# Another placement of the next expert's weight preparation over the half-steps of a fused attention and mixture-of-experts kernel

### What is the reference?

```python
x = x + _L0_conv_ref(_ln_c(x), ...)
t = _to_tokens(x)
# _L0_ffn_ref(_ln_t(t)):
idx = jnp.argmax(probs, axis=-1)
buf = jnp.zeros((E, C, D)).at[idx, pos_safe].set(x, mode='drop')
hmid = jax.nn.relu(jnp.einsum('ecd,edf->ecf', buf, w1) + b1[:, None, :])
ybuf = jnp.einsum('ecf,efd->ecd', hmid, w2) + b2[:, None, :]
y_tok = ybuf[idx, pos_g] * (prb * kept)[:, None]
y = jnp.nan_to_num(y, nan=0.0, posinf=10000.0, neginf=-10000.0)
```

### Which lines change?

The five lists of slots are rewritten. Peaks, roundings and residues go mostly one to a half-step where some half-steps held two; the units and the bound matmuls go to other half-steps. The wait of TensorE ahead of a bound matmul is for the token rows of the next step in both cases now, and ScalarE's program finds its part by its index in the list. No operation is added or left out.

```diff
-        PEAK_SLOTS = [(0, 0), (0, 1), (0, 4), (0, 6)] + [(1, 0), (1, 1), (1, 4), (1, 4)]
-        BOUND_SLOTS = [(1, 0), (1, 6)]
-        UNIT_SLOTS = [(1, 0), (1, 1), (2, 0)]
+        PEAK_SLOTS = [(0, 0), (0, 1), (0, 2), (0, 4)] + [(0, 6), (1, 0), (1, 1), (1, 2)]
+        BOUND_SLOTS = [(0, 6), (1, 4)]
+        UNIT_SLOTS = [(0, 7), (1, 1), (1, 5)]
         UNITS = 11
-        W_SLOTS = [(1, 4), (1, 5), (1, 5), (1, 7)] + [(2, 1), (2, 1), (2, 5), (2, 5)]
-        LO_SLOTS = [(1, 6), (1, 6), (2, 0), (2, 1)] + [(2, 4), (2, 4), (2, 6), (2, 6)]
+        W_SLOTS = [(1, f) for f in (4, 5, 6, 7)] + [(2, f) for f in (0, 1, 2, 3)]
+        LO_SLOTS = [(1, 5), (1, 6), (1, 7), (2, 0)] + [(2, 1), (2, 2), (2, 4), (2, 4)]
...
-                            for n in range(2 * W_PARTS):
-                                if W_SLOTS[n] == (m % EXPERT_STEPS, f):
-                                    round_w(i * 2 + m // EXPERT_STEPS + 1, (m // EXPERT_STEPS + 1) % 2, n)
+                        if not (last and m >= EXPERT_STEPS) and (m % EXPERT_STEPS, f) in W_SLOTS:
+                            round_w(i * 2 + m // EXPERT_STEPS + 1, (m // EXPERT_STEPS + 1) % 2,
+                                    W_SLOTS.index((m % EXPERT_STEPS, f)))
...
-                            pe.wait_ge(xe_lo, i * PAIR + m + (2 if f > 2 else 1))
+                            pe.wait_ge(xe_lo, i * PAIR + m + 2)
                             bound(i * 2 + m // EXPERT_STEPS + 1, BOUND_SLOTS.index((m % EXPERT_STEPS, f)))
```

More of the change, by code:

```diff
@@ L672, in pair @@
                         hidden(s, m, f, i)
-                        if not (last and m >= EXPERT_STEPS):
-                            for n in range(2 * W_PARTS):
-                                if W_SLOTS[n] == (m % EXPERT_STEPS, f):
-                                    round_w(i * 2 + m // EXPERT_STEPS + 1, (m // EXPERT_STEPS + 1) % 2, n)
+                        if not (last and m >= EXPERT_STEPS) and (m % EXPERT_STEPS, f) in W_SLOTS:
+                            round_w(i * 2 + m // EXPERT_STEPS + 1, (m // EXPERT_STEPS + 1) % 2,
+                                    W_SLOTS.index((m % EXPERT_STEPS, f)))
                         if f == 3 and not (last and m == PAIR - 1):
```

### What did one profiled run look like?

How to read it: one execution, slowest core, us unless ns; L and a number is a source line. 1 busy time by engine, 2 the same in 40 slices (tenths; PEclk the granted TensorE clock), 3 DMA queues, 4 the chain that set the end, 5 groups by cost and what they waited for, 6 DMA issues and landing times.

```text
span 976.7 us, 16258 instructions
## 1 busy us (share of the span) xinstructions
PE 854.5 (87%) x4958; PEld 567.7 (58%) x4958; DVE 698.9 (72%) x1595; ACT 621.9 (64%) x962; POOL 246.4 (25%) x222
## 2 busy tenths in 40 slices
PE   4655568999999997999999999989999999999365
PEld 4554546888988985555555555545555555554154
DVE  5887776898888883577777777766777777655543
ACT  6887856661444452687786776865877768766233
POOL 1003007650366554011111212111111222111300
PEclk9676887999999986999999999999999999999765
DMA  6349964620232113504123043141230331000198
GB/s 180 104 117 248 232 141 154 215 79 1 88 120 75 63 54 81 145 21 141 22 85 98 6 120 86 56 115 22 84 105 20 90 110 52 6 1 21 52 384 338
DMA packets 58538, 100.90 MB, mean 103 GB/s; under 512 B 6422, under 2 KB 37194, under 8 KB 58344
## 3 DMA queue, kind: packets, MB, share of 16 engines
q1 hardware_dynamic: 38936, 50.91, 17.9%
q0 software_dynamic: 13664, 38.93, 14.0%
q10 hardware_dynamic: 5872, 10.29, 2.7%
HBM read 51.76 MB, written 53.47 MB: 108 GB/s over the span
## 4 chain that ended last, share of the span: by engine, by line
PE 70%; DMA 7%; ACT 7%; issue 6%; DVE 6%; POOL 2%; ACTq 1%; SPq 1%; DVEq 0%; POOLq 0%
PE banks L1358 24%; PE banks L1341 23%; PE banks L1177 4%; PE banks L1241 4%; DMA y_in<-token_y 4%; PE banks L1302 3%; ACT work L532 3%; DMA slot_rows<-ut,slot 2%; PE banks L1169 2%; PE banks L1371 2%; PE banks L1325 2%; POOL slot_rows L471 2%; ACT ut L532 1%; PE banks L1233 1%; PE banks L1294 1%
## 5 line engine op out<-in xcount | busy, mean ns | idle before, releaser
L1358 PE MATMUL banks<-h_hl,w_hl 128*128 128x480 f16 x1152 | 264.7, 367 | 5.2 <-DVE y L1092 4.7
L1341 PE MATMUL banks<-x_hl,w_hl 128*128 128x480 f16 x1152 | 265.7, 367 | 0.0
L635 ACT ACTIVATE h_hl<-banks,b_here,units 128x480 f16<-128x480 f32 x192 | 143.9, 750 | 130.6 <-PE banks L1341 115.1
L1083 DVE TENSOR_TENSOR h_hl<-h,h_hl 128x480 f16<-128x480 f32 x192 | 125.8, 655 | 134.3 <-ACT h L636 126.1
L482 POOL DMA_INDIRECT token_y<-y_rows,number x96 | 105.2, 1095 | 433.2 <-DVE y_rows L1110 414.1
L1358 PEld LDWEIGHTS banks<-h_hl,w_hl 128*128 128x128 f16 x1152 | 111.9, 98 | 129.1 <-issue 11.3
L1341 PEld LDWEIGHTS banks<-x_hl,w_hl 128*128 128x128 f16 x1152 | 113.0, 98 | 106.0 <-issue 1.3
L636 ACT ACTIVATE h<-banks,b_here,units 128x480 f32<-128x480 f32 x192 | 142.8, 744 | 0.0
L471 POOL DMA_INDIRECT slot_rows<-ut,slot x72 | 79.5, 1105 | 82.2 <-DVE slot L973 65.8
L1302 PE MATMUL banks<-wv,fc 128*128 128x256 f32 x288 | 74.6, 388 | 0.0
L1169 PE MATMUL banks<-ident,work 128*128 128x128 f32 x288 | 50.4, 334 | 22.1 <-DMA work<-in_x 7.9
(11 more groups left out here) (154 smaller groups left out, 1395.6 us busy)
## 6 DMA issues: line engine op xcount, KB each, us to landing
w_raw<-in_w SPq DMA_DIRECT2D x16, 1024.0 KB, 6.0
slot_rows<-ut POOLq DMA_DIRECT2D x8, 1590.0 KB, 35.3
rows<-slot_rows SPq DMA_DIRECT2D x24, 496.9 KB, 6.8
work<-in_x SPq DMA_DIRECT2D x18, 512.0 KB, 3.7
token_y<-ut POOLq DMA_DIRECT2D x6, 1536.0 KB, 7.1
y_in<-token_y SPq DMA_DIRECT2D x18, 512.0 KB, 13.1
out_dram<-planar ACTq DMA_DIRECT2D x18, 512.0 KB, 6.2
ut<-in_inv SPq DMA_DIRECT2D x18, 96.0 KB, 2.3
```

The lines of the kernel that those rows point to most:

```text
L635: act.activation(h_hl[f % 4][:, 0, :], part, ACT.Relu, bias=bias, scale=unit)
L1083: dve.tensor_tensor(part[:, 1, :], h32[f % 2][:, :], part[:, 0, :], ALU.subtract).then_inc(h_lo, 1)
L1341: last = pe.matmul(o, w1_hl[b][:, wp, u, f * P:(f + 1) * P], x_hl[m % 2][:, xp, u, :], start=n == 0, stop=n == 5)
L1358: last = pe.matmul(banks[:, 3 + u, 0:STEP], w2_hl[b][:, wp, f, u * P:(u + 1) * P], part[:, hp, :], start=f == 0 and wp + hp == 0, stop=f = ...
```

### How long did it take before?

| | |
|---|---|
| time, median of 3 | 978.5 us (978.37 to 979.37) |
| profiled execution | 978.5 us, span 976.7 us |
| TensorE matmuls busy | 854.5 us (87%) |
| VectorE busy | 698.9 us (72%) |
| ScalarE busy | 621.9 us (64%) |
| GpSimd busy | 246.4 us (25%) |
| expand groups L1341 | 265.7 us busy, 0.0 idle before |
| project groups L1358 | 264.7 us busy, 5.2 idle before, 4.7 of it until y L1092 |
| VectorE low part L1083 | 125.8 us busy, 134.3 idle before |

### What was predicted before the run?

TensorE was taken to set the pace, delayed where VectorE's copy of y is late. 13 copies at 0.58 (7.5 us) and seven at 0.25 (1.8 us) gave 978.5 + 9.3 = 987.8 us, 8 times in 10 between 983.0 and 991.5.

### Faster or slower?

The edit cost 0.6% of the run time.

The change made the kernel slower: 984.7 us (median of 4, 980.7 to 985.8) against 978.4 us (978.2 to 979.4), a ratio of 1.006 with a 95% interval of 1.0042 to 1.0078. The forecast was 987.8 us within 983.0 to 991.5.

A forecast was written before the change was run, and what follows sets the result against it.

The forecast's parts named there:

- TensorE sets the pace: In the expert stage, expand and project groups follow each other on TensorE at 1.2 us each with almost no gap.
- the first project group of a step has no slack: Third half-step: VectorE's copy of y ended 0.15 us before the project group, which started about 0.1 us late.
- 0.58 us on each copy of steps 0 and 1: Peak reductions put ahead of VectorE's copy of y in seven experts, less the very first step: 13 copies, 7.5 us.
- 0.25 us on each copy of step 2: A residue put ahead of VectorE's copy of y in step 2: seven copies, 1.8 us.
- give back about half: Step 2: ScalarE's double rounding at (2, 1) becomes single, so VectorE gets its operand earlier, returning about half the added cost.
- taking doubled pieces apart would save nothing: The pairs of pieces that the change takes apart were seen to make TensorE wait nowhere, so no saving was counted.
- nothing comes off: No saving was subtracted from the added 9.3 us, as the separated pairs had made TensorE wait nowhere.
- shorter queues at the turn: Loop's turns: a little saved, part of the strongest way to the other side, 977.5 us; no chance of its own given.

### Why the prediction held, and where two steps of it missed

The main cause of the measured outcome, 984.7 us against 978.4, is the work that VectorE got in the third half-step (f=2) of a step: a peak reduction or a residue of the next expert's weights, ahead of the copy of the finished output. TensorE waits for that copy before the first project group of the step, the six matmuls that overwrite the copied bank. With three such pieces to an expert moved there and nothing else changed, the kernel before took 990.9 us instead of 978.4; with those pieces moved out of the third half-steps of the changed kernel, that took 973.4 us instead of 984.7.

- The prediction said that TensorE sets the pace and that the first project group of a step has no slack against VectorE's copy of y, the finished output. Ahead of that group TensorE runs one expand group, six matmuls that do not wait for the copy. In the hardware loop that held. In steps 0 and 1 there, before, the copy mostly started 0.42 us after the expand group and the project group followed 1.34 us after it; after, 1.02 and 1.93 us. In the written-out pairs the copy started 0.17 us after the expand group before, and ended 0.28 us ahead of the project group and not 0.15 as in the loop. So there was some 0.13 us of slack, and the spacing grew by 0.45 us and not by 0.59. TensorE waited there 21 times, for 11.6 us, where it had waited twice, for 4.7 us, 4.16 of them at the loop's turn.
- It put 0.58 us on each copy of steps 0 and 1 and 0.25 us on each copy of step 2, 9.3 us in all. Read as the growth of the spacing from expand group to project group, it was 0.45 to 0.90 us on the twelve in steps 0 and 1 away from the loop's turn, 7.1 us together and 0.59 as a mean. That the mean meets the forecast is in part luck: five copies in the written-out pairs grew by 0.45, five in the loop by 0.58 to 0.66, and two, in step 1 of a pair's first expert, by 0.88 and 0.90. With the peak reduction moved away and the rest of the change kept, 0.24 us of growth were left at those two, so part of it comes from other pieces that were moved; which, is not shown. On the seven in step 2 it was 0.53 to 0.54 us, 3.7 us together and twice what was forecast. The single rounding on ScalarE was counted on to give back about half. In the loop the spacing in step 2 was 1.47 us before, 2.13 with the residue added and the double rounding kept, and 2.00 in the changed kernel, so the rest of the change, the single rounding with it, gave back 0.13 of 0.66 us. This term was mis-sized by 1.9 us.
- It said that taking doubled pieces apart would save nothing, and no saving shows in the ordinary steps, those away from the loop's turn: with the third half-steps free and most else of the change in place, they took 443.6 us against 443.0 before.
- The step that failed outright was "nothing comes off". The two steps at the loop's turn, the one place where the engines jump back to the start of the loop's code, took 45.1 us and not 48.6, though they hold added pieces too. The prediction had only named shorter queues at the turn as a small saving on the other side. What changed is the time of two transfers. The change finished the residues of w2, the second weight matrix, two half-steps earlier, so its 1 MB load for the expert after started 8.9 us ahead of VectorE's jump and not 2.7 us, and a 0.5 MB load of token rows behind it in the queue moved along. VectorE's pause at its jump fell from 6.22 to 2.81 us. With the last residues alone put back to their late place the changed kernel had 6.38 us of pause and took 990.0 us, so the earlier load was worth 5.3 us. With the order of the load queue alone changed, so that neither load was under way at the jump, the kernel before had 2.94 us of pause and took 973.9 us.
- So the result lies below the forecast of 987.8 us because of two errors of opposite sign: the added pieces cost 10.8 us on nineteen copies where 9.3 was put on twenty, and the turn gave back more than that difference where it was put at nothing. That the time lies in the stated range is in part luck.
- The long pause also cost TensorE's clock. In the kernel before, TensorE stood for 4.16 us, and its granted clock was 0.69 of full in the 5 us window after; one expand group took 2.40 us instead of 1.22. With the short pause the clock stayed at 1.00.

In the Trainium skill, the page "Runtime: NRT & Kernel Launch", section "Instruction fetch mechanics", says that engines prefetch their code sequentially by DMA and that a taken branch out of the window that is held stalls until the target is fetched. The traces agree as far as they go: VectorE stops for 2.8 us or more just at the loop's jump, and packets of an instruction queue move in that time, 2 in the kernel before and 2 in the kernel after. With the loads of w2 and of rows under way the same stop took 6.2 to 6.4 us here. That the stop is this fetch is argued from the times of these packets, and no run shows whose code they carried. In the Trainium skill, too, "DMA: Bandwidth & Descriptors", section "Queues, rings and completion order", says that a DMA engine takes turns between its queues, a packet at a time; the instruction packets beside 1,231 load packets fit that, but no run here separates waiting for a turn from a busy memory.

### What carries over to other kernels?

When side work is spread over the slots of a pipeline, look for the slot ahead of the one hand-over that has no slack (here the copy that frees an accumulator bank) and keep it empty; here the even spread gained nothing by itself, and about 0.5 us in each of 20 steps was lost for it. Then look at where the engines jump back in a loop, and keep large loads away from that moment: reordering the load queue alone, so that a weight load came later and a load of rows earlier, took 4.5 us off the kernel.

### What did the runs show of the hardware that was not expected?

The pause of VectorE at the loop's jump has two sizes in six traces: 6.22, 6.43 and 6.38 us where the 1 MB load of w2 was asked for 2.7 us ahead of it, and 2.81, 2.81 and 2.94 us where it was asked for 8 us ahead or more, or only afterwards. The load of rows behind it was asked for 2.0 us ahead in the first three, and about 8 us or more ahead in the others. In the first three traces TensorE stood for 4.2 to 5.0 us there and its granted clock then fell, to 0.69, 0.60 and 0.50 as a mean of the lowest 5 us; in the others it stood for 0.8 to 1.3 us and the clock stayed at 1.00.

The packets of the instruction queue fit a stop for code. In all six traces VectorE's sequencer went on 1.7 to 2.2 us after the last such packet in its pause (placed to within 0.25 us). That packet came 0.7 to 1.1 us after the jump where the load queue was quiet, and 4.0 to 4.7 us after it where the loads were under way. So what was longer with the loads is the time until that packet, and not what follows it. Whether it carried VectorE's code is not shown.
